# Expert down projection of a mixture of experts: contraction split 128 + 48, the 48-row parts of two tiles side by side in two row tiles of TensorE

## What was changed

The down product contracts 128 and 48 rows in place of 88 and 88. The 128-row part of tile n-1 is done in step n. The 48-row parts of an even tile and of the odd tile after it are done together in every second step: the even one on partitions 0 to 47, the odd one on partitions 64 to 111. Even tiles accumulate in ps_a, odd ones in ps_b. The odd tile's 48 weight rows are fetched from DRAM for every odd tile. VectorE scales and copies a result three steps after its tile's up product, ahead of the gate, where before it was one step and behind the gate; the rings of gates and row numbers are longer.

```diff
+EX_UNROLL = 2 * RING
+REST = INTER - P
...
-        w2 = sb("w2", [HALF, 2, EXPERTS * DIM])
+        w2_main = sb("w2_main", [P, EXPERTS * DIM])
+        w2_rest = sb("w2_rest", [P, EXPERTS * DIM])
+        w2_odd = w2_rest[P // 2:P // 2 + REST, 0:RING * DIM].rearrange("p (s d) -> p s d", s=RING)
...
-        hit_gate = sb("hit_gate", [P, 2])
-        sum_row = sb("sum_row", [P, RING], U32)
+        hit_gate = sb("hit_gate", [P, RING])
+        sum_row = sb("sum_row", [P, EX_UNROLL], U32)
...
+        down_bank = (ps_a, ps_b)
...
+        def loads(c):
+
+            return 1 + c % 2
...
+        rest_at = (0, P // 2)
...
-                    sp.dma_start(w2[:], a["w2"]).then_inc(S["experts_in"], 16)
+                    sp.dma_start(w2_main[0:HALF], a["w2"][:, 0]).then_inc(S["experts_in"], 16)
+                    sp.dma_start(w2_main[HALF:P], a["w2"][0:P - HALF, 1]).then_inc(S["experts_in"], 16)
+                    sp.dma_start(w2_rest[0:REST], a["w2"][P - HALF:HALF, 1]).then_inc(S["experts_in"], 16)
...
-                n, k, t = turn * RING + c, c % RING, turn + c // RING
+                n, k = turn * EX_UNROLL + c, c % RING
                 free(sp, S["ex_t_mm"], n - 3)
                 free(sp, S["ex_dest"], n - 3)
                 start = nc.sync.value_load(row_start[0:1, bass.ds(n, 1)], min_val=0, max_val=EMPTY_AT + EMPTY_ROWS - P)
                 sp.dma_start(row_in[:, k], sorted_dram[bass.ds(start, P), :]).then_inc(row_loaded[k], 16)
+                if c % 2 == 1:
+                    e = nc.sync.value_load(eid[0:1, bass.ds(n, 1)], min_val=0, max_val=EXPERTS - 1)
+                    sp.dma_start(w2_odd[:, c // 2], a["w2"][P - HALF:HALF, 1, bass.ds(e * DIM, DIM)]).then_inc(row_loaded[k], 16)
...
-            with sp.Fori(1, PAIR_TILES // RING) as turn:
-                for c in range(RING):
+            for i in range(RING, EX_UNROLL):
+                expert_rows(0, i)
+            with sp.Fori(1, PAIR_TILES // EX_UNROLL) as turn:
+                for c in range(EX_UNROLL):
                     expert_rows(turn, c)
...
-                pe.wait_ge(row_loaded[c % RING], (turn + 1) * 16)
+                pe.wait_ge(row_loaded[c % RING], loads(c) * (turn + 1) * 16)
...
-                for j in range(2):
-                    last = nc.tensor.transpose(ps_c[0:HALF, j * P:(j + 1) * P],
-                                               hidden[:, c % 2, j * HALF:(j + 1) * HALF], ident[:])
-                last.then_inc(S["ex_h_t_mm"], 1)
+                at = rest_at[c % 2]
+                nc.tensor.transpose(ps_c[:, 0:P], hidden[:, c % 2, 0:P], ident[:])
+                nc.tensor.transpose(ps_c[0:at + REST, P:2 * P], hidden[:, c % 2, P - at:INTER], ident[:])\
+                    .then_inc(S["ex_h_t_mm"], 1)
...
+            def turn_of(turn, c):
+
+                return turn + c // RING
...
-                    free(pe, S["ex_down_sb"], n - 1)
-                    for j in range(2):
-                        last = mm(ps_a[:, 0:DIM], hidden_t[0:HALF, (c - 1) % 2, j], w2[:, j, bass.ds(e_before * DIM, DIM)],
-                                  start=(j == 0), stop=(j == 1))
-                    last.then_inc(S["ex_down_mm"], 1)
+                    free(pe, S["ex_down_sb"], n - 2)
+                    mm(down_bank[(c - 1) % 2][:, 0:DIM], hidden_t[:, (c - 1) % 2, 0], w2_main[:, bass.ds(e_before * DIM, DIM)],
+                       start=True, stop=False)
+                    if c % 2 == 0:
+                        even = expert_of(n - 2)
+                        pe.wait_ge(row_loaded[(c - 1) % RING], 2 * (turn_of(turn, c - 1) + 1) * 16)
+                        for k, rest in enumerate((w2_rest[0:REST, bass.ds(even * DIM, DIM)], w2_odd[:, (c - 1) // 2 % RING])):
+                            at = rest_at[k]
+                            mm(down_bank[k][:, 0:DIM], hidden_t[at:at + REST, k, 1], rest,
+                               start=False, stop=True).then_inc(S["ex_down_mm"], 1)
...
-            pe.wait_ge(S["experts_in"], 48)
...
-                n, k = turn * RING + c, c % RING
+                n, k = turn * EX_UNROLL + c, c % RING
                 alone(pool, S["ex_dest"], n + 1, S["pool_waited"])
                 alone(pool, S["ex_down_sb"], n + 1, S["pool_waited"])
 
                 if c >= SUMS or not first:
-                    alone(pool, ex_stored[(c - SUMS) % RING], (turn + (c - SUMS) // RING + 1) * 16, S["pool_waited"])
-                g.indirect_dma_start(out=sum_dram[c % SUMS], out_offset=bass.IndirectOffsetOnAxis(ap=sum_row[:, k:k + 1], axis=0),
+                    alone(pool, ex_stored[(c - SUMS) % RING], (turn * 2 + (c - SUMS) // RING + 1) * 16, S["pool_waited"])
+                g.indirect_dma_start(out=sum_dram[c % SUMS], out_offset=bass.IndirectOffsetOnAxis(ap=sum_row[:, c:c + 1], axis=0),
...
-            def hidden_out(pre, n, c, rows, chunks):
-                dve.wait_ge(S[pre + "_h_t_mm"], n + 1)
-                free(dve, S[pre + "_down_mm"], n - 1)
-                v.tensor_copy(hidden_t[0:rows, c % 2, 0:chunks].rearrange("p j n -> p (j n)"), ps_c[0:rows, 0:chunks * P]).then_inc(S[pre + "_h_t_sb"], 1)
+            def hidden_out(n, c):
+                dve.wait_ge(S["ex_h_t_mm"], n + 1)
+                free(dve, S["ex_down_mm"], n - 1)
+                v.tensor_copy(hidden_t[:, c % 2, 0:2].rearrange("p j n -> p (j n)"), ps_c[:, 0:2 * P]).then_inc(S["ex_h_t_sb"], 1)
...
             def expert_rows(n, c, turn):
 
-                dve.wait_ge(row_loaded[c % RING], (turn + 1) * 16)
-                v.scalar_tensor_tensor(hit[:], row_in[:, c % RING, DIM:DIM + TOPK], eid_f[:, bass.ds(n, 1)],
-                                       row_in[:, c % RING, DIM + TOPK:DIM + 2 * TOPK], ALU.is_equal, ALU.mult).then_inc(S["ex_hit"], 1)
-                free(dve, ex_stored[c % RING], turn * 16)
-                v.tensor_scalar(sum_row[:, c % RING:c % RING + 1], row_in[:, c % RING, DIM + 2 * TOPK:DIM + 2 * TOPK + 1],
+                k = c % RING
+                dve.wait_ge(row_loaded[k], loads(c) * (turn * 2 + c // RING + 1) * 16)
+                v.scalar_tensor_tensor(hit[:], row_in[:, k, DIM:DIM + TOPK], eid_f[:, bass.ds(n, 1)],
+                                       row_in[:, k, DIM + TOPK:DIM + 2 * TOPK], ALU.is_equal, ALU.mult).then_inc(S["ex_hit"], 1)
+                free(dve, ex_stored[k], (turn * 2 + c // RING - 1) * 16)
+                at = c % EX_UNROLL
+                v.tensor_scalar(sum_row[:, at:at + 1], row_in[:, k, DIM + 2 * TOPK:DIM + 2 * TOPK + 1],
                                 spare_row[:], None, ALU.max).then_inc(S["ex_dest"], 1)
                 dve.wait_ge(S["ex_hit"], n * 2 + 1)
-                v.tensor_reduce(hit_gate[:, c % 2:c % 2 + 1], hit[:], axis=X, op=ALU.add).then_inc(S["ex_hit"], 1)
+                v.tensor_reduce(hit_gate[:, k:k + 1], hit[:], axis=X, op=ALU.add).then_inc(S["ex_hit"], 1)
 
             def expert_out(n, c, turn):
+                k = c % RING
                 dve.wait_ge(S["ex_hit"], n * 2 + 2)
                 dve.wait_ge(S["ex_down_mm"], n + 1)
-                free(dve, ex_stored[c % RING], turn * 16)
-                v.tensor_scalar(down[:, c % RING], ps_a[:, 0:DIM], hit_gate[:, c % 2:c % 2 + 1], None, ALU.mult)\
+                free(dve, ex_stored[k], (turn * 2 + c // RING) * 16)
+                v.tensor_scalar(down[:, k], down_bank[c % 2][:, 0:DIM], hit_gate[:, k:k + 1], None, ALU.mult)\
                     .then_inc(S["ex_down_sb"], 1)
 
-            def pass_over(pre, tiles, width, other, rows, chunks, result, before=None):
-                def step(turn, c, i):
-                    n = turn * RING + c
-                    if i is None or i >= 1:
-                        hidden_out(pre, n - 1, c - 1, rows, chunks)
-                    if before and (i is None or i < tiles):
-                        before(n, c, turn + c // RING)
-                    if i is None or i < tiles:
-                        gate(pre, n, c, width, other)
-                    if i is None or i >= 1:
-                        result(n - 1, (c - 1) % RING, turn + (c - 1) // RING)
-
-                for i in range(RING + 1):
-                    step(0, i, i)
-
-                with dve.Fori(1, tiles // RING - 1) as turn:
-                    for c in range(1, RING + 1):
-                        step(turn, c, None)
-                for i in range(tiles - RING + 1, tiles + 1):
-                    step(0, i, i)
-
-            pass_over("ex", PAIR_TILES, INTER, INTER, HALF, 2, expert_out, expert_rows)
+            OUT_LAG = 3
+
+            def expert_step(turn, c, i):
+
+                n = turn * EX_UNROLL + c
+                if i is None or 1 <= i <= PAIR_TILES:
+                    hidden_out(n - 1, c - 1)
+                if i is None or i < PAIR_TILES:
+                    expert_rows(n, c, turn)
+                if i is None or i >= OUT_LAG:
+                    expert_out(n - OUT_LAG, c - OUT_LAG, turn)
+                if i is None or i < PAIR_TILES:
```

(26 more changed lines are left out.)

## What the kernel has to compute

```python
# INTER = 176, DIM = 256, E = 16, TOPK = 4
combine = zeros((T, E)).at[arange(T)[:, None], topi].add(weights)
h = silu(einsum('td,eid->eti', xt, W1)) * einsum('td,eid->eti', xt, W3)
expert_out = einsum('eti,edi->etd', h, W2)
y = einsum('etd,te->td', expert_out, combine)
```

## Baseline

| | |
|---|---|
| time, median of 3 runs | 1151.0 us (1136.15 to 1155.82) |
| time of the profiled execution | 1158.9 us |
| its span | 1156.9 us |
| mean granted TensorE clock | 0.906 of full speed |
| busy: TensorE, VectorE, ScalarE, GpSimd | 962.5, 781.5, 531.2, 666.7 us |
| down product, line 722 | 576 passes, 148.2 us busy |
| up product, line 713 | 576 passes, 196.8 us busy |
| row transposes, line 683; hidden transposes, line 691 | 57.3 and 55.3 us busy |
| 760 to 1000 us, in the expert stage | TensorE 239.16 us busy of 240, VectorE 142.64, granted clock 1.00 |
| the same stretch, DMA | 0.63 busy, 106 GB/s |

### Profiler output for the unedited kernel

How to read it: one execution, slowest core, us unless ns; L and a number is a source line. 1 busy time by engine, 2 the same in 40 slices (tenths; PEclk the granted TensorE clock), 3 DMA queues, 4 the chain that set the end, 5 groups by cost and what they waited for, 6 DMA issues and landing times.

```text
span 1156.9 us, 26250 instructions
## 1 busy us (share of the span) xinstructions
PE 962.5 (83%) x6554; PEld 719.0 (62%) x6585; DVE 781.5 (68%) x2809; ACT 531.2 (46%) x1313; POOL 666.7 (58%) x794
## 2 busy tenths in 40 slices
PE   3689849888988989889898785599999999999910
PEld 1466636666766666666666664377777777777710
DVE  4578658887787877787888845255556555565644
ACT  0356646666566655666576632122222222222214
POOL 4655726767657565675767433166566665666644
PEclk9789979999898988988999967699999999999965
DMA  3043622121111211111124112366666666666667
GB/s 105 24 165 112 180 79 89 44 75 37 60 52 47 65 38 65 47 58 53 37 103 176 42 38 89 94 109 102 107 105 104 109 102 108 105 104 106 99 186 273
DMA packets 84582, 106.86 MB, mean 92 GB/s; under 512 B 10215, under 2 KB 74314, under 8 KB 84171
## 3 DMA queue, kind: packets, MB, share of 16 engines
q1 hardware_dynamic: 56339, 65.60, 18.9%
q0 software_dynamic: 26880, 36.32, 17.8%
q10 hardware_dynamic: 1296, 4.19, 0.9%
HBM read 52.57 MB, written 53.51 MB: 92 GB/s over the span
## 4 chain that ended last, share of the span: by engine, by line
PE 61%; DVE 13%; issue 9%; DMA 7%; ACT 4%; POOL 3%; SPq 2%; DVEq 0%; POOLq 0%; ACTq 0%
PE ps_a L722 10%; PE ps_qkv L713 7%; PE ps_score L713 7%; PE ps_b L594 5%; PE ps_a L603 5%; PE ps_c L576 4%; PE ps_a L654 3%; PE ps_qkv L549 3%; PE ps_kv L683 3%; PE ps_score L563 3%; PE ps_c L691 3%; DMA out_rows<-k_blk 2%; DMA sum_rows<-base 2%; PE ps_b L570 2%; POOL rstd L964 1%
## 5 line engine op out<-in xcount | busy, mean ns | idle before, releaser
L1027 POOL DMA_INDIRECT sum_rows<-prod,sum_row x144 | 223.4, 1551 | 167.4 <-DVE sum_row L1458 121.6
L975 POOL TENSOR_TENSOR prod<-qk 128x256 f32<-128x256 f32 (+3 forms) x128 | 192.3, 1536 | 17.5 <-ACT qk L751 16.0
L983 POOL DMA_INDIRECT sorted_rows<-x,pos x128 | 127.5, 996 | 57.1 <-issue 34.5
L722 PE MATMUL ps_a<-w,c_prob_t 88*128 x576 | 148.2, 379 | 0.7 <-DVE c_prob_t L1450 0.7
L722 PEld LDWEIGHTS ps_a<-w,c_prob_t 88*128 88x128 f32 x576 | 108.9, 189 | 39.4 <-issue 8.8
L751 ACT ACTIVATE k_blk<-ps_kv 128x256 f32<-128x256 f32 x144 | 55.3, 384 | 137.9 <-PE ps_kv L683 137.8
L1152 DVE TENSOR_REDUCE ps_qkv<-prod 128x16 f32<-128x256 f32 (+3 forms) x128 | 98.7, 816 | 22.1 <-POOL prod L975 11.4
L962 POOL TENSOR_TENSOR veps<-mv,eps 128x1 f32<-128x1 f32 x64 | 11.7, 183 | 168.4 <-DVE mv L1198 157.7
L713 PE MATMUL ps_qkv<-w,k_blk 128*128 x288 | 98.5, 465 | 0.0
L713 PE MATMUL ps_score<-w,k_blk 128*128 x288 | 98.3, 464 | 0.0
L777 ACT ACTIVATE k_blk<-ps_kv,k_bias_blk,k_scale_blk 128x128 f32<-128x128 f32 x256 | 95.5, 455 | 0.1
(11 more groups left out here) (227 smaller groups left out, 2153.3 us busy)
## 6 DMA issues: line engine op xcount, KB each, us to landing
k_blk<-sorted_rows SPq DMA_DIRECT2D x144, 133.0 KB, 2.1
w<-in_w SPq DMA_DIRECT2D x3, 2816.0 KB
w<-sum_rows SPq DMA_DIRECT2D x14, 512.0 KB, 6.5
sum_rows<-zeros SPq DMA_DIRECT2D x8, 528.0 KB, 4.9
xt_in<-in_x_t SPq DMA_DIRECT2D x32, 128.0 KB, 2.5
ctx_in<-in_ctx_t SPq DMA_DIRECT2D x32, 128.0 KB
x_in<-in_x SPq DMA_DIRECT2D x32, 128.0 KB, 2.1
sum_rows<-base SPq DMA_DIRECT2D x32, 128.0 KB, 1.9
```

Source lines behind the costliest of these rows:

```text
L722: last = mm(ps_a[:, 0:DIM], hidden_t[0:HALF, (c - 1) % 2, j], w2[:, j, bass.ds(e_before * DIM, DIM)], start=(j == 0), stop=(j == 1))
L975: last = g.tensor_tensor(products(t, r), q[:, 4 * r:4 * r + 4].unsqueeze(2).broadcast_to(shape), k[:, 0:m].unsqueeze(1).broadcast_to(shape ...
L983: g.indirect_dma_start(out=sorted_dram, out_offset=bass.IndirectOffsetOnAxis(ap=pos[:, t.ring, j:j + 1], axis=0), in_=x2[:, t.ring], in_of ...
L1027: g.indirect_dma_start(out=sum_dram[c % SUMS], out_offset=bass.IndirectOffsetOnAxis(ap=sum_row[:, k:k + 1], axis=0), in_=down[:, k], in_of ...
```

## A guess before measuring

TensorE was taken to set the expert stage's pace, 144 steps of 2.51 us, about 360 us. Two steps growing from 5.0 to about 5.4 us add 29 us over 72 pairs: predicted 1178 us, range 1150 to 1204.

## Timing with the edit

New time over old: 1.146, so slower.

The changed kernel takes 1309.4 us (median; 1302.66 to 1319.17), the kernel before 1152.8 us in the runs beside it: a ratio of 1.146, 95% interval 1.127 to 1.164. The change costs about 157 us. Disturbed runs are left out of the ratios, but not out of the medians. The part ahead of the expert stage ends between 721 and 742 us in the eight traces, in kernels that differ only behind that point, but for the way the down weights are loaded, so they are compared by the length of that stage: from the first row transposes to the last, as a tile query of ps_kv gives it (min/median/max of the duration in ns, then first and last start in us).

The account below looks back on a forecast made before the run.

Parts of the forecast that it names:

- its terms, 1151.0 and 29: Expert stage: two steps take about 5.4 us against 5.0, and 72 pairs times 0.4 add 29 us to the kernel before.
- the price of a late start: Main down product in the expert stage: waiting for the result copy, it starts after 1.75 us instead of 1.41, 0.34 later.
- The light step hides this 0.34 us in its idle time: Step without the pair: idle TensorE time absorbs the down product's later start, so only the step with the pair pays.
- the 5.4 forecast: Two expert-stage steps, one with the pair and one without: about 5.4 us together, against 5.0 before.
- forecast 2.5: Step without the pair: 0.43 us of down product saved, but it idles for SiLU and gate, staying near 2.5 us.
- forecast 2.95: Step with the pair: 0.45 + 1.20 + 0.43 + 0.53 + 0.34 = 2.95 us.
- the light step can't use all of its saved passes: Step without the pair: 0.43 + 0.22 us cannot cover the 0.81 us to the gate's end and some 0.1 after.
- The price of the pair: The two 48-row parts on overlapping row tiles: 0.43 us plus some 0.1 for the change of tiling.
- strongest case for a faster kernel: Result copy runs ahead of row work, step without the pair takes 2.3 us, two steps 4.8; kernel near 1136 us.
- fall in the new gaps: Granted clock: a fall in TensorE's new idle gaps would add to the slow side; no size given.

## Afterwards

### Why the prediction was wrong

**The direction was right, the size was wrong by a factor of nearly six.** The forecast was 1178 us, 27 more than the kernel before, with a range to 1204 (its terms, 1151.0 and 29, add up to 1180); the kernel took 1309.4, 157 more than the 1152.8 beside it.

**The main cause is the place of one copy.** In the changed kernel VectorE scales and copies the result of tile n-3 in step n, behind the copy of the hidden transposes and the row work, and the main down product of that same step has to wait until it has left the bank. With only that copy moved to the front of VectorE's step, the expert stage fell from 511.2 to 406.8 us and the kernel to 1199.5 us. The reverse agrees: the same late copy put into the kernel before, without pair, split or row tiles, lengthened its stage from 362.3 to 473.8 us and the kernel to 1266.7 us. So about 105 of the stage's 149 us are this wait and what it entails. The prediction had seen this wait, but its price for the whole change, this wait included, was 29 us. Here and below, a heavy step is one with the 48-row parts of a pair in it, and a light step one without.

**The step that failed was the price of a late start.** The prediction had the down product start 1.75 us after the hidden transposes in place of 1.41. Measured: 1.94 us (1001.25 to 1003.19). The row work ended after 1.16 us, as forecast at 1.17, and the copy took 0.48; but a gap of 0.05 us stood ahead of the copy, and the hand-over from VectorE to TensorE took 0.25 us, not the 0.1 that the forecast took from no row. That makes the wait 0.52 us in place of 0.34: from the up product's start to the down product's, 1.72 against 1.20. The forecast counted it once in two steps; it came in both.

The larger error lay behind it. "The light step hides this 0.34 us in its idle time" was false. What follows the down product was priced at the length of its passes, 0.43 us, as if TensorE still had its instructions lined up. They follow at that pace only while TensorE is behind its program. After a wait they start late: the row transposes 0.86 us after the main product, the pair 0.77 us after it, and the row transposes 0.86 us after the pair. With the copy moved to the front and TensorE's register loads of expert numbers made early, the same three distances were 0.44, 0.53 and 0.63 us. So two steps take 6.90 us in place of the 5.4 forecast, and 7.10 averaged over the stage (511.2 over 72 pairs): the light one 3.06 us (forecast 2.5), the heavy one 3.84 (forecast 2.95). The kernel with both of these edits took 5.26 us for two steps. Of the 1.64 us by which the changed kernel's two steps are above that, 1.04 are the two waits and 0.89 the late starts behind them, less 0.3 us by which the hidden transposes and the up product behind them come later in the kernel with both edits, where they wait for the gate.

**Most of the late starts is register work, which the forecast had no term for.** With TensorE's loads of expert numbers moved ahead of the wait, the copy staying where it was, the same three distances fell to 0.53, 0.62 and 0.64 us, which is 0.70 of the 0.89. The stage lost only 37 us, as the edit gathered three register loads at the start of each turn of eight tiles. There the main product came 2.74 us after the up product, where in the changed kernel it was 1.61. The loads cost time without the wait as well. With the copy moved first, the row transposes started 0.98 us after the pair in the first step of a turn, and 0.63 with the loads early; but the main product at that place then came 2.51 us after the up product in place of 1.19, so that the stage gained 2.4 us in all. In the kernel before with the late copy, where each step has one such load, early loads were worth 10 of 111 us by one trace of each. What the rest of the late starts is made of was not isolated.

**That the light step can't use all of its saved passes was right, but this was not what set the time of the changed kernel.** The forecast said that the hidden transposes have to wait for SiLU and the gate, so that a step with half a down product idles and stays near 2.5 us. With the copy moved first and early register loads the light step did wait 0.36 us for the gate, and took 2.35 us from one hidden transposes to the next (915.25 to 917.60), 0.15 less than forecast.

**The price of the pair was too low.** The forecast was 0.43 us, and 0.1 for the tiling, which no row gave. The row tiles do overlap in full (starts at 1003.96 and 1003.97), but from the main product to the row transposes the heavy step of the kernel with both edits takes 1.16 us. That is 0.3 more than 0.43 for the main product and 0.43 for the pair, and not 0.1 more. With the pair taken apart, one row tile a step, four passes took 1.15 us in place of 0.86, and the kernel took 1195.6 us, no different from 1194.0 with the pair; its regular steps were 0.40 us longer for two tiles, but it has two register loads together at the start of a turn and not three. In the trace the weights are not loaded ahead across a change of tiling. So even without the wait, the pair gains 0.12 us of TensorE in two steps, the gate's latency takes 0.28 of it back, and the kernel stays 3.8% slower than before. Of the 42 us by which its stage is longer, 20 are accounted for by the regular steps. The other 22 lie mostly at the start of each loop turn, where the main product starts 2.51 us after the up product with three register loads together, 1.74 with two and 1.19 with one (medians over the turns 2.48, 1.66 and 1.31). In the kernel with only the copy moved, the 44 us left are in part the same loads at their old places.

**The forecast's strongest case for a faster kernel did not come about.** It wanted the copy to run ahead of the row work, which the program order forbids, and two steps at 4.8 us; even with the copy first and the register loads early they took 5.26. Nor did the clock add anything, which the forecast had feared to fall in the new gaps: the granted clock of the changed kernel was 1.00 from 760 to 1240 us. With the extra weight transfers the DMA engines were 0.49 busy, against 0.63 before.

### What to carry to other kernels

When one engine reuses a buffer, ask in which step the other empties it and behind what; a copy that used to be done one step ahead and is now done in the same step is a wait in every step, even if its own length has not changed. Price a new wait on the busiest engine at more than its length: add the hand-over (0.25 us here) and the late start of everything issued behind it (0.2 to 0.4 us for each group here), because an engine that has caught up with its program no longer hides register loads and weight loads. Register loads that are moved out of such a place should not be gathered in another: three together, in place of one, cost 1.2 us here. Count the passes that row tiles save against the change of tiling: here two float32 passes of 256 columns saved (0.43 us) stood against 0.3 us for going in and out, and 0.12 was left.

### What the runs showed of the hardware

A group of four float32 passes of 256 columns takes 0.86 us when TensorE is behind its program, and 1.15 us when two of them are on a row tile, as the weights at both changes are then loaded only when the passes before them end, with 0.33 us of idle time of the weight load each time. TensorE's register loads of expert numbers add 0.35 us to the distance from the pair to the row transposes in the first step of a loop turn (0.98 against 0.63), and one, two and three of them between the up product and the main down product go with distances of 1.31, 1.66 and 2.48 us there (medians over the turns). A matrix product that waits for VectorE starts 0.25 us after the record of VectorE's instruction ends, in the kernels with and without row tiles alike (1002.94 to 1003.19; 1003.47 to 1003.72); the hidden transposes, which wait for a gate in the same way, start their weight load 0.05 us after it. Why the two differ is not known.
